# A long convolution with a routed low-rank linear layer: another order of the opening, and half of the first filter load from a second copy by GpSimd's queue

**Trace summary.** The page is one execution under the profiler, slowest core; times in us unless marked ns, Lnnn a source line. Parts: engine busy times, 40 slices in busy tenths (PEclk is TensorE's granted clock), DMA queues, the critical chain, the costliest instruction groups (busy, mean ns, idle before and its releaser), DMA issues.

```text
span 338.8 us, 8179 instructions
## 1 busy us (share of the span) xinstructions
PE 307.5 (91%) x2892; PEld 232.7 (69%) x2892; DVE 218.6 (65%) x768; ACT 162.0 (48%) x323; POOL 3.8 (1%) x20
## 2 busy tenths in 40 slices
PE   0148898699999999999999999999999999999996
PEld 0026875657778696868777786869686877868664
DVE  7983998986666668476656666674867465433232
ACT  3996799557354444627282644445372422201000
POOL 4000000000000000000000000000000000000000
PEclk9999999979999999999999999999999999999999
DMA  7947964058746657392918365574839282913011
GB/s 264 413 139 226 327 197 188 3 174 276 263 180 194 251 185 259 124 319 72 335 69 268 144 217 225 179 263 143 295 86 354 70 301 90 305 68 126 2 62 62
DMA packets 33281, 65.39 MB, mean 193 GB/s; under 512 B 7402, under 2 KB 9706, under 8 KB 33260
## 3 DMA queue, kind: packets, MB, share of 16 engines
q1 hardware_dynamic: 33260, 65.10, 55.6%
HBM read 55.55 MB, written 8.68 MB: 190 GB/s over the span
## 4 chain that ended last, share of the span: by engine, by line
PE 80%; DVE 12%; DMA 3%; ACT 2%; issue 1%; SPq 0%; DVEq 0%
PE lin L573 50%; PE conv L548 25%; PE lin L593 4%; DVE w_lo L674 2%; DMA toep<-kernels 2%; DMA kernels<-k_parts 1%; PE k_sums L521 1%; DMA rate<-rates 1%; DVE kern L674 1%; DVE y_lo L990 1%; DVE res L674 1%; DVE ex_p L674 1%; DVE y L674 0%; PE z_turned L583 0%; DVE sm_n L674 0%
## 5 line engine op out<-in xcount | busy, mean ns | idle before, releaser
L573 PE MATMUL lin<-w_hi,y_hi 128*128 128x364 f16 x384 | 122.5, 319 | 0.1
L573 PE MATMUL lin<-w_hi,y_lo 128*128 128x364 f16 x384 | 122.3, 319 | 0.0
L573 PE MATMUL lin<-w_lo,y_hi 128*128 128x364 f16 x384 | 122.3, 318 | 0.0
L548 PE MATMUL conv<-x_hi,toep 128*128 128x256 f16 (+7 forms) x1024 | 102.8, 227 | 4.1 <-DMA toep<-kernels 1.7
L548 PE MATMUL conv<-x_lo,toep 128*128 128x256 f16 (+7 forms) x512 | 95.6, 227 | 0.0
L548 PEld LDWEIGHTS conv<-x_hi,toep 128*128 128x128 f16 x1024 | 79.8, 98 | 9.3 <-issue 3.2
L573 PEld LDWEIGHTS lin<-w_hi,y_lo 128*128 128x128 f16 x384 | 37.4, 97 | 22.4 <-issue 0.2
L434 ACT ACTIVATE y_hi<-y 128x1024 f16<-128x1024 f32 x16 | 16.9, 1056 | 75.0 <-DVE y L674 75.0
L674 DVE SCALAR_TENSOR_TENSOR y<-conv,y_scale,mask 128x256 f32<-128x256 f32 x64 | 28.0, 479 | 37.1 <-PE conv L548 37.1
L573 PEld LDWEIGHTS lin<-w_hi,y_hi 128*128 128x128 f16 x384 | 37.5, 98 | 20.9 <-issue 0.7
L573 PEld LDWEIGHTS lin<-w_lo,y_hi 128*128 128x128 f16 x384 | 37.6, 98 | 20.4 <-issue 0.3
(11 more groups left out here) (157 smaller groups left out, 271.1 us busy)
## 6 DMA issues: line engine op xcount, KB each, us to landing
toep<-kernels SPq DMA_DIRECT2D x32, 1024.0 KB, 8.2
xc<-x_cols SPq DMA_DIRECT2D x16, 512.0 KB, 3.8
res<-x_rows SPq DMA_DIRECT2D x16, 512.0 KB, 10.2
out<-res SPq DMA_DIRECT2D x15, 512.0 KB, 2.8
w_raw<-weights SPq DMA_DIRECT2D x4, 1092.0 KB, 8.0
kernels<-k_parts SPq DMA_DIRECT2D x64, 4.0 KB, 1.4
swapped<-wave SPq DMA_DIRECT2D x26, 32.0 KB, 2.4
b_raw<-lora_b SPq DMA_DIRECT2D x1, 512.0 KB, 13.6
```

Source lines behind the costliest of these rows:

```text
L548: mm = pe.matmul(conv[h // 2][:, h % 2, d:BLOCKS], toep[:, u, h, part, d * P:(d + 1) * P], x[:, u, h, 0:n], start=(d == 0 and part == 0 an ...
L573: mm = pe.matmul(lin[c][:, 0:CH], first[:, u, k], second[:, k, c * CH:(c + 1) * CH], start=(k == 0 and first is y_hi and second is w_hi), ...
```

**Starting point.**

| | before |
|---|---|
| median of 3 runs | 341.07 us |
| the profiled execution's own time | 340.62 us |
| its span in the profile | 338.8 us |
| TensorE (PE) busy | 307.5 us, 91% |
| VectorE (DVE) busy | 218.6 us, 65% |
| ScalarE (ACT) busy | 162.0 us, 48% |
| GpSimd (POOL) busy | 3.8 us, 1% |
| DMA moved | 65.39 MB, mean 193 GB/s |

**Computes.**

```python
# u: (32, 64, 1024), mask: position < length of the sequence
K = 2 * real(einsum('hn,hnl->hl', C * (exp(dtA) - 1) / A, exp(dtA[:, :, None] * arange(L))))
y = (causal_convolution(u * mask, K) + u * mask * D[:, None]) * mask
out = y @ W.T + b
scores = y @ gate_w.T + gate_b              # four ranks: 8, 16, 32, 64
r = rank of the highest score, per row      # its weight is 1
return u + out + y @ A[:r].T @ B[:, :r].T
```

**Patch.** The order of the opening is changed on four engines, and the first of the two loads of tile 0's filters is cut in two by partitions. In short:

- SyncE loads partitions 0 to 63 of that first load. GpSimd waits for the filters' split, stores the two features a second time (into `second`), and loads partitions 64 to 127 from there through its own queue. `convolve` of tile 0 waits for both.
- TensorE: 4 warm-up matmuls, then the reach and the squares of tile 1, then 6 more, in place of 8; the filters of tiles 2 and 3 are summed earlier in the convolutions; the waves of tile 3 are swapped by TensorE in place of a DMA; tiles 0 to 3 now use the form of `sum_waves` with four small matmuls, which only tiles 0 and 1 had.
- ScalarE: the square and the split of tile 1's input come before later squares of the weights; the sine of tile 3 comes right behind that of tile 2 (`phase` has two buffers).
- VectorE: tile 1's scales and split and tile 3's phases go ahead of the first convolution's results; tile 3's modes and filters go ahead of the bias; the two splits of the low-rank matrix and of the bias are one operation.

```diff
-WARM_UP = 8
+WARM_UP = (4, 6)
+APART = 4
 def kern_steps(g):
-    return 2 * g if isinstance(g, int) and g < 2 else 5 * g - 6
+    return 2 * g if isinstance(g, int) and g < APART else 5 * g - 3 * APART
...
-        phase = sb("phase", [P, 2, HT, STEP])
+        phase = sb("phase", [P, 2, 2, HT, STEP])
...
# SyncE
                 for p in range(PAIRS):
                     sp.wait_ge(k_out[p], t * 32 + 32)
+                    to = P // 2 if isinstance(t, int) and (t, p) == (0, 0) else P
                     src = bass.AP(scratch.tensor, t * (HT * 2 * KROW) + (2 * p * 2 * KROW + 1),
-                                  [[1, P], [KROW, 4], [1, LENGTH]])
-                    sp.dma_start(toep[:, u, 2 * p:2 * p + 2].rearrange("p h s n -> p (h s) n"), src)\
+                                  [[1, to], [KROW, 4], [1, LENGTH]])
+                    sp.dma_start(toep[0:to, u, 2 * p:2 * p + 2].rearrange("p h s n -> p (h s) n"), src)\
...
+            sp.dma_start(bass.AP(second.tensor, 0, [[KROW, 4], [1, P]]), zeros[0:4]).then_inc(second_pad_out, 16)
...
-            swap_waves(3, 1)
             store_kernels(3)
...
# GpSimd, behind its constants
+            pool.wait_ge(k_split, 1)
+            for j in range(2):
+                pool.dma_start(bass.AP(second.tensor, j * 2 * KROW + P, [[STEP, STEP], [KROW, 2], [1, STEP]]),
+                               k_parts[STEP * j:STEP * (j + 1)]).then_inc(second_out, 16)
+            pool.wait_ge(second_pad_out, 16)
+            pool.wait_ge(second_out, 32)
+            pool.dma_start(toep[P // 2:P, 0, 0:2].rearrange("p h s n -> p (h s) n"),
+                           bass.AP(second.tensor, P // 2 + 1, [[1, P // 2], [KROW, 4], [1, LENGTH]]))\
+                .then_inc(second_in, 16)
...
# ScalarE
-            turn_waves(1)
+            turn_waves(1, 1)
             split_x(0, 0)
             square_w(2)
+            square_x(1, 1)
             square_w(4)
-            square_x(1, 1)
-            turn_waves(2)
+            split_x(1, 1)
+            turn_waves(2, 0)
+            turn_waves(3, 1)
             square_w(6)
-            split_x(1, 1)
...
             square_x(2, 0)
             damp_waves(3, 1)
-            turn_waves(3)
             act.wait_ge(b_in, 16)
             act.activation(b_hi[:], b_raw[:], ACT.Copy).then_inc(b_hi_set, 1)
-            act.wait_ge(bias_in, 32)
-            act.activation(b_low[HALF:P], bias_raw[HALF:P], ACT.Copy).then_inc(bias_hi_set, 1)
+            act.wait_ge(bias_in, 48)
+            act.wait_ge(bias_kept_set, 2)
+            act.activation(b_low[:], bias_raw[:], ACT.Copy, scale=bias_kept[:]).then_inc(bias_hi_set, 1)
...
# TensorE
                         pe.wait_ge(toep_in[u][h // 2], uses(t, u))
+                        if isinstance(t, int) and (t, h) == (0, 0):
+                            pe.wait_ge(second_in, 16)
...
-                if (t, h) == (0, 1):
-                    sum_reach(1)
-                    sum_squares(1, 1)
...
-                if (t, h) == (1, 1):
+                if (t, h) == (1, 0):
                     sum_waves(2, 0)
+                if (t, h) == (2, 1):
+                    sum_waves(3, 1)
                 if (t, h) == (2, 2):
-                    sum_waves(3, 1)
                     turn_z(0)
...
                     if k == 3:
                         sum_reach(2)
                         sum_squares(2, 0)
+                    if k == 6:
+                        swap_waves(3, 1)
...
-            warm_up(WARM_UP)
+            warm_up(WARM_UP[0])
+            sum_reach(1)
+            sum_squares(1, 1)
+            warm_up(WARM_UP[1])
             convolve(0, 0)
...
# VectorE
             take_kernels(1)
-            multiply_ramp(2)
-            wrap_phases(2)
+            multiply_ramp(2, 0)
+            wrap_phases(2, 0)
+            scale_x(1, 1)
+            multiply_ramp(3, 1)
+            wrap_phases(3, 1)
             set_mask()
+            scale_y(1)
+            split_x(1, 1)
             finish_waves(2, 0)
+            weigh_re(2, 0)
...
-            scale_x(1, 1)
             sum_w()
-            weigh_re(2, 0)
-            take_y(0, 0, 0)
             weigh_im(2)
             weigh_sum(2)
-            split_x(1, 1)
+            take_y(0, 0, 0)
             scale_w()
             unscale_y(0)
-            scale_y(1)
             unscale_y(1)
             take_y(0, 0, 1)
+            take_kernels(2)
             split_w(0)
-            take_kernels(2)
-            split_w(1)
             split_y(0, 0)
-            for k in range(2, 5):
+            for k in range(1, BLOCKS):
                 split_w(k)
-            multiply_ramp(3)
-            wrap_phases(3)
-            for k in range(5, BLOCKS):
-                split_w(k)
+            finish_waves(3, 1)
             scale_x(2, 0)
             take_y(1, 1, 0)
             take_y(1, 1, 1)
             split_x(2, 0)
-            finish_waves(3, 1)
+            weigh_waves(3, 1)
             scale_y(2)
             unscale_y(2)
+            pick_rank(0, 0)
+            take_kernels(3)
             split_b()
-            pick_rank(0, 0)
-            weigh_waves(3, 1)
-            split_bias()
             split_z(0)
             split_y(1, 1)
             finish(0, 0)
-            multiply_ramp(4)
-            wrap_phases(4)
-            take_kernels(3)
+            multiply_ramp(4, 0)
+            wrap_phases(4, 0)
             finish_waves(4, 0)
```

More of the change, by code:

```diff
@@ L58, in kern_steps, with build @@
 def kern_steps(g):
-    return 2 * g if isinstance(g, int) and g < 2 else 5 * g - 6
+    return 2 * g if isinstance(g, int) and g < APART else 5 * g - 3 * APART
 def uses(t, u):
     return (t - u) * 8 + 16
-def build(nc, x_rows, x_cols, lengths, rates, coefs, skip, weights, bias, lora_b, gate_b, scratch, out):
+def build(nc, x_rows, x_cols, lengths, rates, coefs, skip, weights, bias, lora_b, gate_b, scratch, second, out):
     with ExitStack() as ctx:
@@ L136, in build @@
         bias_raw = sb("bias_raw", [P, LENGTH])
+        bias_kept = sb("bias_kept", [P, 1])
         b_hi = sb("b_hi", [P, LENGTH], F32R)
@@ L184, in build @@
         stored = [sem("stored0"), sem("stored1")]
-        pad_out = sem("pad_out")
+        pad_out, second_pad_out, second_out, second_in = map(sem, ("pad_out", "second_pad_out", "second_out", "second_in"))
         k_out = [sem(f"k_out{p}") for p in range(PAIRS)]
@@ L216, in build @@
         k_reach_set, k_reach_done, y_scale_set = map(sem, ("k_reach_set", "k_reach_done", "y_scale_set"))
+        bias_kept_set = sem("bias_kept_set")
+        y_unscale_set = sem("y_unscale_set")
         mask_set = sem("mask_set")
@@ L318, in _ @@
             sp.wait_ge(bias_zeroed, 1)
+            sp.dma_start(bias_raw[0:HALF], lora_b[0:HALF]).then_inc(bias_in, 16)
             for row in (HALF, LAST):
@@ L396, in damp_waves, with turn_waves @@
                 ins.then_inc(damp_set, 1)
-            def turn_waves(g):
+            def turn_waves(g, r):
                 act.wait_ge(wrapped_set, g + 1)
-                act.activation(phase[:], phase[:], ACT.Sin, bias=quarter_rad[:], scale=-TURN).then_inc(trig_set, 1)
+                act.activation(phase[:, r], phase[:, r], ACT.Sin, bias=quarter_rad[:], scale=-TURN).then_inc(trig_set, 1)
             def square_x(t, u):
@@ L453, in _ @@
                 .then_inc(half_set, 1)
-            turn_waves(0)
+            turn_waves(0, 0)
             damp_waves(1, 1)
@@ L483, in _ @@
             split_z(0, 0)
-            turn_waves(4)
+            turn_waves(4, 0)
             def step(t, u):
@@ L494, in step @@
                 if known(t + 3, TILES):
-                    turn_waves(t + 3)
+                    turn_waves(t + 3, 1 - u)
                 if known(t + 2, TILES):
@@ L514, in sum_waves @@
                     pe.wait_ge(k_split, g)
-                    pe.wait_ge(y_scale_set, 4 * g - 3)
-                if isinstance(g, int) and g < 2:
+                    pe.wait_ge(y_scale_set, 3 * g - 2)
+                if isinstance(g, int) and g < APART:
                     for h in range(HT):
@@ L586, in multiply_z @@
                 if isinstance(t, int) and t == 0:
-                    pe.wait_ge(b_low_set, 2)
+                    pe.wait_ge(b_hi_set, 1)
+                    pe.wait_ge(b_low_set, 1)
                 pe.wait_ge(z_lo_set, t + 1)
@@ L681, in _ @@
             link(dve.memset(skip_wide[:], 0.0))
+            dve.memset(bias_kept[:], 1.0).then_inc(bias_kept_set, 1)
+            dve.wait_ge(bias_kept_set, 1)
+            dve.memset(bias_kept[HALF:LAST], 0.0).then_inc(bias_kept_set, 1)
             dve.wait_ge(rates_in, 16)
@@ L742, in features, with multiply_ramp, wrap_phases @@
                 return slice(g * HT, g * HT + HT) if isinstance(g, int) else bass.ds(g * HT, HT)
-            def multiply_ramp(g):
+            def multiply_ramp(g, r):
+                if later(g, 2):
+                    dve.wait_ge(wave_set, g - 1)
                 if later(g, 1):
```

(50 more changed lines are left out.)

**Effect.** New time over old: 1.0075, so slower.

The change makes the kernel slightly slower: 343.94 us median (340.49 to 345.05, 20 runs) against 340.51 us (338.71 to 342.37, 20 runs) for the kernel before in the same series. The ratio is 1.0075, 95% interval 1.0053 to 1.0097. The profiled execution took 344.47 us, its span is 342.7 us (before: 340.62 and 338.8).

What follows compares the result with a forecast made beforehand. Where the change acts, suppliers hold up TensorE; behind the opening it is busy without a gap. Gains 0.4 + 1.5 + 1.1 + 2.5 + 1.5 - 0.7 = 6.3 us, taken as 5.9, gave 335.2 us, range 332.5 to 338.6.

Steps and rivals of the forecast that it cites:

- the opening's term: At the first convolution: halving the first filter load ends it 1 to 2 us sooner; 0.4 us counted as gain.
- GpSimd's queue stores as fast as SyncE's: In the opening: a condition for both halves of the first filter load being there near 26 us; SyncE's store takes 2.75 us.
- half the bytes take half of 6.17 us: In the opening: GpSimd's half load takes about half the 1 MB load's time, so both halves are there near 26 us.
- The warm-up argument: Before the first convolution: ten warm-up matmuls end near 28 us, so it starts about where it did, only warmer.
- The pause in the middle: In the reordered middle: TensorE's longest wait, 2.5 us, goes, and with it the lower clock behind it, about 1.5 us.
- TensorE's wait for `k_reach`: In the middle: the third kernel group is taken before the bias and results, so this longest wait, 2.5 us, goes.
- the lower clock behind it: Behind the middle pause: granted clock of 0.90 and 0.76 in two stretches of 5 us goes, gaining about 1.5 us.
- wait of 1.1 us for the sums of the fourth tile's filters: In the middle: with the third group's swap on TensorE and its mode earlier, this wait of 1.1 us goes.
- wait of 1.5 us for `x_lo`: In the middle: the second tile's split and scales move to an idle stretch of VectorE, so this 1.5 us wait goes.
- The 0.7 us allowed for the bias product: In the middle: a new wait of the bias product for b_low, estimated as a loss of 0.7 us.
- The counter-case: In the opening: GpSimd's half lands 10 us late, some 9 us stay against 5.9 gained, 344 us; slower was given 0.06.
- a class that was given 0.16: For the whole kernel: the chance that the time lies within 1% of before; faster by over 1% was given 0.78.

**Why the prediction was wrong.**

The forecast was 335.2 us, a gain of 5.9 us; the kernel became 3.4 us slower.

**The main cause is GpSimd's half load.** It holds the first convolution until 33.89 us, 5.8 us later than before. With the half taken out and the new order kept, the kernel took 338.27 us (ratio to before 0.9937, interval 0.9908 to 0.9966); with the half alone and the order of before, 345.62 us (1.016, 1.0123 to 1.0197). By the medians the two effects, -2.4 and +5.0 us, give +2.6 us by addition, near the +3.4 us measured.

**The step that failed was the opening's term.** It assumed that GpSimd's queue stores as fast as SyncE's and that half the bytes take half of 6.17 us, so that both halves would be there near 26 us. From the first store's issue to the half's own issue 6.0 us passed (18.81 to 24.82), and the half took 8.93 us: it was there at 33.75 us. The forecast had no row of that queue, and filled the gap by scaling the bytes: it counted a gain of 0.4 us for the opening, which cost 5.8. Three things were left out.

- Half the bytes do not take half the time, on SyncE's queue either: SyncE's half, 512 KB, landed 5.4 us after its issue in the change, against 6.17 us for the whole 1 MB of before.
- GpSimd's half is not alone. With both of SyncE's loads held back until it had landed it took 4.74 us, with the second one held 6.44, with none 8.93 (9.03 with the order of before). Its first packets moved 1.2 to 1.4, 2.6 to 3.0 and 4.6 to 4.8 us after the issue. So the cut onto two queues gave no second set of DMA engines here. The Trainium skill ("DMA: Bandwidth & Descriptors", section "SWDGE vs HWDGE vs iDMA") says that each DMA engine serves its queues in turn, a packet at a time. The trace of the change agrees for 29 to 33 us, where the two queues hold 53.1% and 51.1% of the engines. It shows no such turns from 25 to 29 us, where 449 packets were SyncE's and none GpSimd's; whether GpSimd's were ready then, no run shows.
- Even alone the half lands too late: 29.56 us, against 27.95 us for the whole load of before. The same page of the Trainium skill (section "Anatomy of one DMA — SWDGE (gpsimd) path") fits such a DMA as 2.0 us plus its bytes over 436 GB/s, an estimate of 3.2 us for these 0.52 MB; the measured 4.74 us decides.

That GpSimd's queue stores as fast as SyncE's held where the order of before was kept: its stores took 2.65 us there. In the change they took 4.79, and this has another cause: the change also has SyncE load 256 KB of the low-rank matrix (`bias_raw[0:HALF]`, "the bias rows") ahead of the first filters' store, in a line that the diff as printed leaves out. With these rows moved behind the filter loads, the new order alone issued its first load at 21.52 us in place of 23.63. In the change GpSimd's half was issued 2.1 us later than with the order of before, which lacks the rows (24.82 against 22.70), and from 20 to 22 us SyncE's queue moved 0.51 MB in the one and 0.13 MB in the other. So of the 5.8 us, about 2 us go to the bias rows and 3.8 us to the half; a run of the change with the rows alone moved is lacking, so this division is argued. The forecast had no term for the rows.

**The warm-up argument failed with it.** Ten warm-up matmuls were to bring the first convolution to the higher rate. They ended near 28 us, TensorE then stood for 5.8 us, and the convolution of the first two features took 5.71 us, nearly as slow as the first feature of before (3.04 us for one). Where the wait was gone the argument held: with the whole load by SyncE and the bias rows moved back, the first convolution began at 27.82 us, 0.27 us behind the warm-up, and two features took 3.21 us. TensorE then stood for 2.38 us until the second tile's filters landed, as forecast, and took up the second tile at 36.80 us against 37.19 before, the 0.4 us that were counted.

**The pause in the middle moved; it did not go.** The forecast counted 2.5 us for TensorE's wait for `k_reach` (VectorE's bound of the fourth tile's filters) and 1.5 us for the lower clock behind it. The k_reach wait did go. But with it gone TensorE reached the second tile's turned product before VectorE had its `z_open` (the part of the product that the chosen rank keeps): a wait of 2.0 us there, in the change and with the new order alone. In the change the clock fell behind it as before, to 0.83 over 80 to 90 us. From the turned product to the fourth tile's convolution the change took 6.47 us, the new order alone, whose clock stayed up there in its profiled execution, 4.79: the fall costs 1.7 us. The kernel before, with the clock up there, took 4.74 us for it, and the new order with the bias rows moved back, where it fell, 6.49. That VectorE's work takes part in this wait was seen in the new order alone with 1.6 us of that work left out, 0.70 us of it right ahead: the wait fell by 0.65 us. That it alone sets the wait is not shown.

**The other terms.** TensorE's wait of 1.1 us for the sums of the fourth tile's filters went. Its wait of 1.5 us for `x_lo` (the low part of the split input) went with the new order alone, but is still 1.1 us in the change. The 0.7 us allowed for the bias product is not among TensorE's waits. With the opening about as forecast, in the new order with the whole load and the bias rows moved back, the kernel took 337.46 us against 340.35 (ratio 0.9889, 0.9827 to 0.9951): a gain of 2.9 us by the medians, not 5.9. In its profile the second tile's linear layer began 4.7 us sooner than before, and the fourth tile's convolution 2.5 us: the `z_open` wait and the clock behind it took the rest back.

**The counter-case had the right mechanism.** The slower side was named as a half that lands 10 us late, of which some 9 us stay, at 344 us. It came 5.8 us late; 344 us was reached with the lesser delay because the gains to set against it were smaller too. Its time came out right by two errors. Like the measured time it lies within 1% of before, a class that was given 0.16.

**What to carry to other kernels.**

A load that is cut over two queues is as late as its later part: ask for a row of the new queue in this program, and where there is none, count with a full load's time and not with the share of bytes. Look for what else the change puts on a queue ahead of a latency-bound store; 256 KB cost 2.1 us here. And when one wait of an engine is taken away, follow it to its next supplier before counting the wait, and the clock behind it, as gained: here 2.5 us became 2.0 us ten microseconds later.

**What the runs showed of the hardware that was not expected.**

- On this kernel GpSimd's queue started its packets 1.2 to 1.4 us after the issue with nothing else in flight, 2.6 to 3.0 us after it with one load of SyncE's in flight, and 4.6 to 4.8 us after it with two; 0.5 MB took 4.74, 6.44 and 8.93 us.
- On SyncE's queue 1 MB to 128 partitions took 6.17 us, and 0.5 MB to 64 partitions of it 5.4 us, each with another 1 MB behind it.
- The two filter loads of the first tile move slowly at first: in the trace of before SyncE's queue moved 0.97 MB from 23 to 27 us with the engines 79.8% busy, and 0.82 MB in the next 2 us at 105.1%. In the change the same queue moved 0.89 MB in 4 us at 88.8%.
- A pause of TensorE of about 2 us was followed by the lower clock in some cases and not in others. With the new order alone 2.09 us before 29.93 us and 1.91 us before 40 us were followed by 0.50, and 1.96 us before 76.78 us was not; with the bias rows later 1.95 us before 73.53 us was, at 0.71 and 0.50 in two stretches of 2 us; with less VectorE work, 2.65 us before 29.89 us was, at 0.50, and pauses of 0.9 and 1.3 us were not. Whether this makes the spread of the change's runs (340.49 to 345.05 us) is not shown: the three with a mean granted clock of 1.0 took 340.49, 340.8 and 342.52 us, the others, at 0.985 to 0.995, 341.62 to 345.05 us, but not in the order of their clocks.
- The granted clock of the profile does not tell all of TensorE's rate. Behind the pause of 5.8 us in the change it reads 1.00 from 34 to 39 us, and yet matmuls of 256 columns start 0.22 us apart there, where they start 0.11 us apart in the new order alone at 30 us, at the same reading.
